# The expert stage of a graph layer with batches of 256 rows, w2 from a ring as PE's fixed operand, and a router on raw rows

## The diff under test

Batches hold 256 rows (SIDES = 2 halves of 128), so there are 33 instead of 59. Per batch SP issues three loads: w1, w2 of the batch's expert into a ring of six, and 256 rows; it waits for one more signal before it reuses a slot (b_down). PE holds w2 fixed and streams the activations, so y comes out feature-major; ACT adds b2 as a bias on the way out of PSUM (batch_kept), PE turns y back in two blocks (batch_back), DVE copies it, POOL scatters it in two indirect DMAs. b2 is looked up per batch in the tables.

The router is changed too, which the short name doesn't say. The logits are computed from the rows before normalisation: Wr is scaled by gamma and centred over the features once (sum_router, centre_router), PE multiplies x (read feature-major, x_feat) and the mixed state by it two chunks behind (raw_logits), and DVE combines the two by the diagonal, scales by the deviation and adds a constant (three more operations in route). turn_back, rows_back and logits are gone. route and place run two chunks behind, route at the head of DVE's chunk, place after nodes_kept. DVE's wait for the dispatch constants moves from ahead of chunk 0 to behind its edge step. SP loads x_feat ahead of x_kept, and w2 and b2 for all experts no longer.

```diff
-BATCHES = 2 * TILES + E - 1
+SIDES = 2
+BATCH = SIDES * 128
+BATCHES = -(-2 * NP // BATCH) + E - 1
...
             sp.wait_ge(g_mm, TILES * NCH + FREE)
+            sp.dma_start(x_feat, x_t).then_inc(feat_in, 16)
             sp.dma_start(x_kept, x.rearrange("(t p) f -> p t f", p=128)).then_inc(back_in, 16)
             sp.dma_start(consts_f, dispatch_in).then_inc(dispatch_in_sem, 16)
-            sp.dma_start(w2_sb, w2.rearrange("e (a p) d -> p e a d", p=128)).then_inc(dense_in, 16)
-            sp.dma_start(b2_by, b2.rearrange("e d -> (e d)").partition_broadcast(128)).then_inc(dense_in, 16)
...
                 if n >= NX:
                     sp.wait_ge(b_turned, n - NX + 1)
                     sp.wait_ge(b_hid, n - NX + 1)
+                    sp.wait_ge(b_down, n - NX + 1)
                 sp.dma_start(w1_ring[:, n % NX, :], w1[bass.ds(e, 1), :, :].squeeze(0)).then_inc(b_in[n % NX], 16)
-                sp.dma_start(batch[:, n % NX, :], sorted_dram[bass.ds(at, 128), :]).then_inc(b_in[n % NX], 16)
+                sp.dma_start(w2_ring[:, n % NX, :, :], w2[bass.ds(e, 1), :, :].squeeze(0).rearrange("(a p) d -> p a d", p=128))\
+                    .then_inc(b_in[n % NX], 16)
+                sp.dma_start(batch[:, n % NX, :, :], sorted_dram[bass.ds(at, BATCH), :]
+                             .rearrange("(k p) f -> p k f", p=128)).then_inc(b_in[n % NX], 16)
...
                 pool.wait_ge(l_slots, g + 1)
+                pool.wait_ge(n_normed, g + 1)
...
+                for k in range(SIDES):
+                    nc.gpsimd.indirect_dma_start(
+                        out=y_dram[:, :], out_offset=bass.IndirectOffsetOnAxis(ap=where_i[:, n, k:k + 1], axis=0),
+                        in_=y_sb[:, n % NY, k, :], in_offset=None).then_inc(b_out[n % NY], 16)
...
+            def batch_kept(n):
+
+                act.wait_ge(b_down, n + 1)
+                if n >= 2:
+                    act.wait_ge(b_back, n - 1)
+                nc.scalar.activation(y_t[:, n % 2, :], bank[4 + n % 2][:, 0:BATCH], ACT.Identity, bias=b2_by[:, n:n + 1])\
+                    .then_inc(b_kept, 1)
...
-                order.done(nc.vector.tensor_tensor(logit, bank[2][:, 0:nt * E].rearrange("p (t e) -> p t e", e=E),
-                                                 br_bc.unsqueeze(1).broadcast_to(wide), ALU.add))
+                order.done(nc.vector.tensor_tensor(logit, mixed, diag_of[:, t0:t1].unsqueeze(2).broadcast_to(wide), ALU.mult))
+                order.done(nc.vector.tensor_tensor(logit, logit, own, ALU.add))
+                order.done(nc.vector.tensor_tensor(logit, logit, stats[:, 1, t0:t1].unsqueeze(2).broadcast_to(wide),
+                                                   ALU.mult))
+                order.done(nc.vector.tensor_tensor(logit, logit, br_bc.unsqueeze(1).broadcast_to(wide), ALU.add))
...
             for c in range(BEYOND + 1):
-                if due(c, 4) is not None:
-                    place(due(c, 4))
+                if due(c, 2) is not None:
+                    route(due(c, 2))
...
                 if 1 <= c <= NCH:
                     nodes_kept(c - 1)
+                if due(c, 2) is not None:
+                    place(due(c, 2))
                 if due(c, 1) is not None:
                     deviations(due(c, 1))
-                if due(c, 3) is not None:
-                    route(due(c, 3))
...
             def batch_y(n):
-                e = dve.value_load(expert_i[0:1, n:n + 1], min_val=0, max_val=E - 1)
-                dve.wait_ge(b_down, n + 1)
+                dve.wait_ge(b_back, n + 1)
...
+            def raw_logits(c):
+                c0, w = CHUNKS[c]
+                g = [g for g, chunks in enumerate(SETS) if c in chunks][0]
+                pe.wait_ge(dve_mixed, c + 1)
+                if c == 0:
+                    pe.wait_ge(feat_in, 16)
+                    pe.wait_ge(l_router, 1)
+                if c == SETS[g][0] and g > 0:
+                    pe.wait_ge(l_slots, g)
+                for k, source in enumerate((x_feat[:, c0:c0 + w], temporary(c, 3))):
+                    for t in range(w // 128):
+                        at = 64 * k + E * (c0 // 128 + t - OF_SET[g][0])
+                        last = nc.tensor.matmul(bank[2][:, at:at + E], source[:, 128 * t:128 * (t + 1)], router,
+                                                start=True, stop=True)
+                last.then_inc(l_raw, 1)
...
-                if due(c, 3) is not None:
-                    logits(due(c, 3))
-                    if c >= NCH:
-                        ranks(due(c, 3))
+                if 2 <= c <= NCH + 1:
+                    raw_logits(c - 2)
...
                 for a in range(HALVES):
-                    last = nc.tensor.matmul(bank[5 + n % 2][:, 0:H], act_h[:, n % 3, a, :],
-                                            w2_sb[:, bass.ds(e, 1), a, :].squeeze(1), start=a == 0, stop=a == HALVES - 1)
-                last.then_inc(b_down, 1)
+                    last = nc.tensor.matmul(bank[4 + n % 2][:, 0:BATCH], w2_ring[:, n % NX, a, :], act_h[:, n % 3, a, :],
+                                            start=a == 0, stop=a == HALVES - 1)
+                last.then_inc(b_down, 1)
...
+            def batch_back(n):
+                pe.wait_ge(b_kept, n + 1)
+                if n >= 2:
+                    pe.wait_ge(b_y, n - 1)
+                for k in range(SIDES):
+                    last = nc.tensor.transpose(bank[6 + n % 2][:, 128 * k:128 * (k + 1)], y_t[:, n % 2, 128 * k:128 * (k + 1)],
+                                               ident[:, :])
+                last.then_inc(b_back, 1)
...
                 if 0 <= n + 2 < BATCHES:
                     batch_hidden(n + 2)
+                if 0 <= n + 1 < BATCHES:
+                    batch_down(n + 1)
                 if n >= 0:
-                    batch_down(n)
+                    batch_back(n)
```

More of the change, by code:

```diff
@@ L331, in graph_layer_kernel @@
         dve_edge, dve_node, dve_mixed = (sem(n) for n in ("dve_edge", "dve_node", "dve_mixed"))
[L332 to L335, removed]
+        n_turned, n_kept, n_inverse, n_normed = (sem(f"n_{n}") for n in ("turned", "kept", "inverse", "normed"))
+        feat_in = sem("feat_in")
+        l_scaled, l_sums, l_router, l_raw, l_gap, l_weights, l_hot, l_rank, l_slots = (sem(f"l_{n}") for n in (
+            "scaled", "sums", "router", "raw", "gap", "weights", "hot", "rank", "slots"))
         sorted_out, tables_ready, sorted_clear, zeros_ready = (sem(n) for n in (
@@ L338, in graph_layer_kernel @@
         b_in = [sem(f"b_in{k}") for k in range(NX)]
-        b_masked, b_turned, b_input, b_hid, b_act, b_down, b_y = (sem(f"b_{n}") for n in (
-            "masked", "turned", "input", "hid", "act", "down", "y"))
+        b_masked, b_turned, b_input, b_hid, b_act, b_down, b_kept, b_back, b_y = (sem(f"b_{n}") for n in (
+            "masked", "turned", "input", "hid", "act", "down", "kept", "back", "y"))
         b_out = [sem(f"b_out{k}") for k in range(NY)]
@@ L361, in ahead @@
             return scans[:, (nt - 1).bit_length() % 2, 7:7 + nt, :]
-        def quads_until(g):
-            return sum(len(fours(k)) for k in range(g))
         def due(c, ago):
             return LAST_OF.get(c - ago) if c >= ago else None
-        BEYOND = len(CHUNKS) + 4
+        BEYOND = len(CHUNKS) + 1
         GROUPS = [(q, range(4 * q, min(4 * q + 4, TILES))) for q in range(-(-TILES // 4))]
@@ L836, in rows_normed @@
                 act.wait_ge(n_inverse, g + 1)
-                for t0, t1 in fours(g):
-                    for t in range(t0, t1):
-                        last = nc.scalar.activation(
-                            rows_out[:, t, :, 0:H], x_kept[:, t, :].unsqueeze(1).broadcast_to([128, 2, H]), ACT.Identity,
-                            bias=stats[:, 5, t:t + 1], scale=stats[:, 1, t:t + 1])
[L842 to L848, removed]
-                    act.wait_ge(n_back, quads_until(g) + k + 1)
-                    at = t0 - OF_SET[g][0]
-                    nc.scalar.activation(normed_f[:, at * 128:(at + t1 - t0) * 128], bank[2][:, 0:(t1 - t0) * 128],
-                                         ACT.Identity, bias=beta_sb, scale=gamma_sb).then_inc(n_input, 1)
+                for t in range(*OF_SET[g]):
+                    last = nc.scalar.activation(
+                        rows_out[:, t, :, 0:H], x_kept[:, t, :].unsqueeze(1).broadcast_to([128, 2, H]), ACT.Identity,
+                        bias=stats[:, 5, t:t + 1], scale=stats[:, 1, t:t + 1])
+                last.then_inc(n_normed, 1)
             def weigh(g):
@@ L867, in _ @@
                     nc.scalar.activation(temporary(c, 1), temporary(c, 1), ACT.Tanh).then_inc(act_etanh, 1)
-                if due(c, 2) is not None:
-                    rows_back(due(c, 2), 0)
                 if c < NCH:
@@ L886, in batch_in @@
                     act.wait_ge(b_hid, n - 2)
-                nc.scalar.activation(turned[:, n % 3, :], bank[n % 2][:, 0:128], ACT.Identity, bias=beta_sb,
```

(5 more changed lines are left out.)

168 lines of the change are left out of this document (86 added, 82 removed).

## What the kernel has to compute

```python
x = x + gnn(layernorm(x), adj, ...)        # ... = de * edge_gru + dn * node_gru
xn = layernorm(layernorm(x)) * gamma + beta
logits = xn @ Wr + br
top_vals, top_idx = top_k(logits, 2);  w = softmax(top_vals)
for e in range(8):
    h = gelu(xn @ W1[e] + b1[e])            # 128 -> 256
    y += (h @ W2[e] + b2[e]) * w_full[e]    # 256 -> 128
x = x + y
```

## Where the time went without the edit

| | |
|---|---|
| median of 3 runs | 1077.2 us (1075.85 to 1083.14) |
| profiled execution | 1081.5 us, span 1079.6 us |
| PE, DVE, ACT, POOL busy | 83%, 67%, 59%, 12% of the span |
| TensorE clock granted, mean | 0.911 |

### One profiled run, no edit

How to read it: one execution, slowest core, us unless ns; L and a number is a source line. 1 busy time by engine, 2 the same in 40 slices (tenths; PEclk the granted TensorE clock), 3 DMA queues, 4 the chain that set the end, 5 groups by cost and what they waited for, 6 DMA issues and landing times.

```text
span 1079.6 us, 11791 instructions
## 1 busy us (share of the span) xinstructions
PE 900.6 (83%) x2889; PEld 477.1 (44%) x2889; DVE 719.9 (67%) x1385; ACT 633.8 (59%) x968; POOL 133.9 (12%) x174
## 2 busy tenths in 40 slices
PE   5999999996999999999999999998978211778770
PEld 5633343474754344444444444453434201556650
DVE  6433334624998999999999999975767614333335
ACT  0655556413998889989899898962433311444440
POOL 0000000000000000100000100100013563333440
PEclk9999999997999999999999999999989555887785
DMA  9776777021499667454564542213000011333337
GB/s 264 274 253 242 247 251 253 2 95 8 131 305 320 148 168 175 115 131 110 142 191 116 139 110 85 91 38 88 1 5 25 32 47 56 107 111 112 112 100 193
DMA packets 121135, 145.57 MB, mean 135 GB/s; under 512 B 14304, under 2 KB 75778, under 8 KB 120306
## 3 DMA queue, kind: packets, MB, share of 16 engines
q1 hardware_dynamic: 117522, 137.54, 43.6%
q0 software_dynamic: 3552, 7.31, 2.0%
HBM read 122.00 MB, written 22.83 MB: 134 GB/s over the span
## 4 chain that ended last, share of the span: by engine, by line
PE 33%; issue 24%; DVE 19%; SPq 8%; DMA 5%; ACT 4%; DVEq 3%; another core or an unknown queue 2%; POOL 1%; ACTq 0%; POOLq 0%
PE psum L1612 14%; DVE work L1242 9%; PE psum L1729 5%; PE psum L1695 3%; DVE big L1251 3%; DMA big<-adj_cols_dram 2%; SPq L545 2%; SPq L544 2%; SPq L550 2%; SPq L549 2%; DVEq L1242 2%; PE psum L1768 2%; PE psum L1763 1%; PE psum L1764 1%
## 5 line engine op out<-in xcount | busy, mean ns | idle before, releaser
L1729 PE MATMUL psum<-big,h 128*128 128x512 f32 (+1 forms) x1092 | 445.3, 569 | 17.2 <-DVE big L1251 17.1
L1729 PEld LDWEIGHTS psum<-big,h 128*128 128x128 f32 x1092 | 206.7, 192 | 254.8 <-issue 179.3
L1251 DVE TENSOR_TENSOR big<-work,big 128x1536 f32<-128x1536 f32 (+1 forms) x182 | 299.0, 1643 | 9.2 <-ACT work L783 3.6
L781 ACT ACTIVATE work<-work,shift 128x1024 f32<-128x1024 f32 (+1 forms) x182 | 197.9, 1087 | 45.6 <-DVE work L1242 42.7
L1612 PE MATMUL psum<-big,h 128*128 128x512 f32 x312 | 146.3, 612 | 0.0
L1242 DVE TENSOR_SCALAR work<-rows,h 128x512 f32<-128x512 f32 x312 | 137.1, 481 | 3.2 <-POOLq L602 3.2
L783 ACT ACTIVATE work<-work,shift 128x512 f32<-128x512 f32 (+1 forms) x182 | 123.1, 676 | 0.0
L777 ACT ACTIVATE work<-rows,h 128x512 f32<-128x512 f32 x156 | 110.2, 706 | 0.0
L581 POOL TENSOR_SCALAR_AFFINE_SELECT big<-big 128x128 f32<-128x128 f32 x50 | 22.7, 454 | 642.1 <-DMA big<-adj_cols_dram 639.9
L1612 PEld LDWEIGHTS psum<-big,h 128*128 128x128 f32 x312 | 56.6, 191 | 68.8 <-issue 68.3
L655 ACT ACTIVATE work<-big 128x2048 bf16<-128x2048 f32 (+1 forms) x42 | 75.0, 1785 | 2.7
(11 more groups left out here) (260 smaller groups left out, 765.3 us busy)
## 6 DMA issues: line engine op xcount, KB each, us to landing
big<-adj_cols_dram SPq DMA_DIRECT2D x30, 2048.0 KB, 8.1
sorted_dram<-zeros SPq DMA_DIRECT2D x16, 838.5 KB, 14.4
big<-adj_cols_dram SPq DMA_DIRECT2D x9, 1024.0 KB, 7.0
big<-adj_cols_dram SPq DMA_DIRECT2D x6, 1536.0 KB, 6.5
rows<-w_dram SPq DMA_DIRECT2D x59, 128.0 KB
rows<-stats_dram SPq DMA_DIRECT2D x1, 4608.0 KB, 27.9
rows<-stats_dram SPq DMA_DIRECT2D x1, 3840.0 KB, 20.9
rows<-sorted_dram SPq DMA_DIRECT2D x59, 64.5 KB
```

The costliest lines, as they stand in the source:

```text
L781: nc.scalar.activation(both, both, ACT.Exp, bias=shift[:, 0:1], scale=-1.0)
L1251: nc.vector.tensor_tensor(wadj[:, k % 2, :, 0:w], wexp[:, (n + k) % SLOTS, :, 0:w], ring[:, bass.ds(place, 1), 0:w].broadcast_to([128, HEA ...
L1729: done = nc.tensor.matmul(sums[i], h[:, t, 0:H], wadj[:, t % 2 if v == "plain" else 0, i, 0:w], start=t == 0, stop=t == TILES - 1)
```

## On the chip

Change in run time: -4.2%.

The changed kernel took 1034.6 us (median of 4 runs, 1030.33 to 1038.55) beside 1079.5 for the kernel before: a ratio of 0.958 (95% interval 0.953 to 0.964). The forecast was 1016 with a range of 1003 to 1042: right in direction and inside the range, but 18.6 us too fast. On the 1077.2 us that the forecast started from, 0.9575 is 1031; the kernel before came out at 1079.5 to 1084.4 in the five sets of runs, so some 3 of the 18.6 us are the base. The rest stands in the profiled execution: 1032.75 us where the steps summed to 1020.2.

A forecast was written before the change was run, and what follows sets the result against it. SP's serial queue was taken to pace the batch stage. Gains of 27.3 us up to the first batch and 34.0 in the batch stage make 61.3, off 1077.2: 1016 us, own range 1005 to 1028, 8-in-10 range 1003 to 1042.

The forecast's parts named there:

- Rival A: Batch stage: SP's issue price follows the descriptors, 3.7 us a batch, stage 22 us longer, 1038 us; chance 0.16.
- Rival B: Routing of the last set: its raw logits wait for the end of POOL's scatters, 7 us lost, 1023; chance 0.13.
- Bound of the batch stage: SP's serial queue paces the batches, 33 instead of 59, at 3.0 us each; stage 115.2 us against 149.2, gain 34.0.
- The bare step: SP's batch step without blocked issues: 2.16 us, one more DMA 0.52, one more wait below 0.1, together 2.78.
- the term of the held-up issues: SP's batch step: issues its queue blocks, about 0.15 us as now (2.93) or 0.37 scaled with packets (3.15); taken 3.0.
- The two ends of the bound: SP's step per batch: bounds 2.75 and 3.4 us, a batch-stage gain of 42 or 21 us.
- Rival C: Batch stage: PE stays at the lower clock level, 4.3 us a batch, 42 us more, 1058; chance 0.07.
- D: Batch stage: PE at the lower level and no overlap with ACT's copies, 5.3 us a step, 1090; chance 0.03.
- Recurrent stage: Two PE waits at ranks go, 15.4 us at most; DVE then limits, last chunk mixed at 837, gain 7.5, bounds 0 and 15.4.
- The early constants: Start of the recurrent stage: DVE's wait for the dispatch constants behind the first edge step, minus 1 to plus 3 us, taken 0.
- Tail: Last chunk to first batch: slots at 845.7, last scatter 875.0, first issue 878.9 against 906.20; gain 27.3, 7.5 of it recurrent.
- End of the stage: Last batch issue to SP's first read of y, with ten scatters after the last mask: 18.2 us against 11.85 before.

The follow-up runs named there:

- e5: Changed kernel with w1 and w2 of all experts loaded once into SBUF and copied to the ring by DVE: 1024.6 us, 0.945 of before.
- f1: Changed kernel with only the first of POOL's two scatters of y per batch: 1016.3 us, 0.937 of before.
- f3: Changed kernel with batches of 128 rows, each batch's y scattered twice, the second time to an unread scratch tensor: 1120.0 us, 1.033 of before.
- e2: Changed kernel with batches of 128 rows again (59 batches), three loads each: 1083.0 us, 1.001 of before.
- e3: Changed kernel with DVE's wait for the dispatch constants moved from chunk 0 to chunk 2: 1030.9 us, 0.954 of before.
- g0: The changed kernel itself run once more, unaltered, as a reference: 0.957 of before.

## Looking back

### Why the prediction was right, and where it was too good

*The range.* 1034.6 us lies above the forecast's own range of 1005 to 1028 (1031, on its own base, does too). It lies inside 1003 to 1042 because that range made room for rivals A and B, and neither came as priced; to that extent the hit is luck. Where the gain comes from was right; the size of one term was not.

*Bound of the batch stage.* Right that SP's queue had no waits for slots and that PE and ACT fit under it. The bare step, forecast 2.78 with the wait, is 2.70 to 2.75. Wrong is the term of the held-up issues: taken as some 0.2 us, it is 0.5. The two ends of the bound asked whether it goes with batches or with packets; it goes with POOL's scatters, which the prediction counted only as POOL's own 2.54 us. 3.22 for 3.0 over 32 steps is 7.0 us. Half the batches with twice the scatters each could save only SP's share: by e5 the two scatters of a batch cost 3.04 us even where SP waits for slots, so between the 2.54 of POOL's row and that number lie 0.5 us that no row of one engine shows. Taking all weight loads off SP gave back only 0.2 of the 3.22.

*Rival A* gave 3.7 us and is refuted by f1 and f3, though e2 alone spoke for it; an undisturbed issue of 256 rows takes 0.37 us (985.52), no longer than one of 128. *Rival C and D*: the granted clock is 0.92 in the stage, and PE paces nothing. *Rival B*: the 17 us stop of the last set's logits did not return: the first routing operation of that set starts at 853.39, 2.3 us after its logits and 0.1 us behind ACT's weights of the set before, for which it waits too (L853, over at 853.29), with POOL in its fifth scatter. Before, that start stood at 885.64, at the last of 32 scatters in a row; the logits were over at 868.53, and the trace records their signal at 885.62. That is the late signal found here, at its longest, but it was not tried by itself.

*Recurrent stage.* Right: the waits at ranks are gone from the chunks and the last chunk is mixed at 836.58 (forecast 837). That this agrees to 0.4 us is partly luck: the stage began 1.4 us later (725.00 for 723.56), and the early constants cost what is said next, so the chunks themselves took some 4 us less than their sum. The early constants, taken as 0 with a bound of 3, cost 2.5 (e3).

*Tail.* Set 2's slots at 847.4 (forecast 845.7): DVE stood 2.09 us ahead of its first routing operation (838.67), though PE's logits for it were over at 828.24, a wait that the sum doesn't have. The last scatter started at 877.07 (875.0), without a stop. The tables took 19.2 us beside the scatters where 13.8 was the bound; "neither is late" still held, by 0.4 us, as the last scatter was late too. From its landing (879.37) SP's two loads took 2.4 us instead of 1.56. First issue at 881.76 for 878.9: 2.9 us, of which 2.1 are the scatter's and 0.8 the loads'.

*End of the stage.* 21.3 us after the last issue, forecast 18.2; in g0 it is 17.2. The term was right to what one execution differs from another; here POOL had twelve scatters left after the last mask instead of ten, and stood 2.06 us amid them for DVE's copy.

7.0, 2.9 and 3.1 make 13.0 us, against 12.55 by which the profiled execution missed its sum; the two issues taken as 1.04 were 0.77, and the rest is rounding. The bounds for the step (2.75 to 3.4) held.

The Trainium skill, SBUF — State Buffer, section SBUF: two separate sides, tells of the other direction: a DVE copy of float32 within SBUF keeps GpSimd from writing the descriptors of its DMAs. In e5 DVE does such a copy of 128x512 for each batch, and POOL's scatters beside it keep their 1.27 to 1.30 us; here it is DVE, ACT and SP that stand. The Trainium skill, DMA: Bandwidth & Descriptors, section SWDGE vs HWDGE vs iDMA, calls DMAs of the hardware queue immune to that lock; SP's queue is of that kind (hardware_dynamic in the trace), and the table above shows that SP's loads are still not free of POOL's scatters.

### What to carry to other kernels

When a serial issuing engine paces a stage and a change halves its steps but doubles another engine's indirect DMAs per step, price those beside it, not only on their own queue: run the step with one scatter left out before believing the sum. Look for one symptom on several engines: waits that last long after the work waited for is over, and that end at the same moment. Then a faster program on one of them gives little. And separate what one edit changes together: the batch of 128 rows alone would have convicted the descriptors.

### What the runs showed of the hardware

Not expected: POOL's indirect scatters hold up the other engines, and where the trace has the record, it is the engines' signals to each other and to themselves that come late. Single scatters 2.8 us apart cost SP 0.14 us each; two per 3.2 us cost 0.5 to 0.6 us a pair; in long rows DVE's operations of 0.19 us stand 0.70 apart or wait 0.97 for one another, ACT and DVE stood 3 us for groups of PE that were over, and before the change one signal was 17 us late. On SP register operations and DMA issues stretch as well (924.03). The scatters themselves stay at 1.27 us. The scatters don't pile up in their queue: in the row of 32 before the change the packets of the last moved 1.55 to 1.9 us after its issue, as those of the first. The length of the row matters: eight scatters of the last set before (892.85 to 902.34) ran beside tables of 11.4 us with no such gaps, while in the changed kernel's row of 24 DVE's came from the eleventh scatter on, and in the batch stage six in a row were enough. Why the signals are late is open, and so is how long POOL must rest: 0.5 us after each pair is too short; with 1.8 us after each scatter (2.80 less 0.97, e2) little is left. All times here were taken with the profiler's records on. Whether these take part was not tried; that records are missing just there (the trace of the changed kernel has 239 of the 832 counts of the sorted rows' landings) leaves it a rival. So is the scatters' traffic as against POOL's work in issuing them: no run separates the two.
